# Moving the residual add of the attention stage from VectorE to GpSimd

## The edit

The add of `b_xa` to `h_all` leaves VectorE's part of the step and becomes the last thing that GpSimd does in its part of the same step, behind the second layer norm's factors and ahead of the eight indirect DMAs. GpSimd waits for `xa_done` and keeps its counter of finished work in order (`settle`). VectorE's wait at the end of the stage for all sums is dropped. The wait of `b_xa`'s next writer for the sum stays (`after(dve, sum_done, f - 1)`).

```diff
@@ GpSimd, part 5 of the step @@
                         settle(pool, s)
                         nc_g.tensor_tensor(rs2[c5][:, 1, :], rs2[c5][:, 0, :], nm2[:], ALU.mult).then_inc(rs2_done, 1)
+
+                        pool.wait_ge(xa_done, f + 1)
+                        settle(pool, s)
+                        hs = s.h[:, bass.ds(f * G, G), :]
+                        nc_g.tensor_tensor(hs, xa[c5][:], hs, ALU.add).then_inc(sum_done, 1)
 
                     if on(7):
                         pool.wait_ge(slot_done, z + 1)
@@ VectorE, part 5 of the step @@
                         stats(lambda t: xa[e][:, t, :], bn2, mv2[e], bn2_done, mv2_done, f)
-                        hs = s.h[:, bass.ds(f * G, G), :]
-                        V.tensor_tensor(hs, xa[e][:], hs, ALU.add).then_inc(sum_done, 1)
@@ VectorE, end of the stage @@
                 dve.wait_ge(counted, 1)
-                dve.wait_ge(sum_done, GROUPS)
```

## What the kernel has to compute

```python
def ffn(x, ...):
    x1 = layernorm(x, ln1_g, ln1_b)
    q, k, v = x1 @ wq, x1 @ wk, x1 @ wv              # 8 heads of 16
    attn_out = softmax(q @ k.T * dh ** -0.5) @ v @ wo
    x = x + attn_out                                  # b_xa in the kernel
    x2 = layernorm(x, ln2_g, ln2_b)
    ...                                               # top 2 of 64 experts
    return x + moe_out

h = h + ffn(_layernorm(h), ...)                       # h + x + moe_out
```

## Baseline

| | |
|---|---|
| median of 3 runs | 1436.3 us (1429.77 to 1437.98) |
| profiled execution: its own time | 1437.98 us |
| profiled execution: its span | 1436.3 us |
| busy PE / DVE / ACT / POOL, share of the span | 80% / 64% / 60% / 60% |
| the same from 400 to 900 us (500 us of the attention stage) | 445.23 / 434.67 / 392.42 / 366.29 us |
| mean granted TensorE clock | 0.936 |

### Its profile

One profiled execution on the slowest core, in us unless ns is written; L12 is line 12 of the kernel. 1 busy time (PEld: TensorE's weight loads), 2 busy tenths in 40 slices (PEclk: granted clock), 3 DMA queues, 4 the chain that ended last, 5 costly groups with the idle time before them and its releaser, 6 DMA issues. The chain is left out here.

```text
span 1436.3 us, 36055 instructions
## 1 busy us (share of the span) xinstructions
PE 1152.1 (80%) x11349; PEld 924.2 (64%) x11350; DVE 912.7 (64%) x2644; ACT 857.6 (60%) x1738; POOL 861.8 (60%) x1156
## 2 busy tenths in 40 slices
PE   0999999997888889998898998607898898888500
PEld 0688888885676677676667776406777787777500
DVE  2888888885578888888888888521222222223187
ACT  1777777775687888877778886303343434344265
POOL 6888877733327777777777776762253444443333
PEclk9999999999899999999999999658999999999855
DMA  7879888831001111111111111102535544435199
GB/s 209 273 249 278 264 263 259 262 110 67 2 31 62 60 53 53 53 58 51 47 43 38 41 38 40 37 19 87 176 105 166 181 150 143 154 99 192 63 363 330
DMA packets 112474, 185.56 MB, mean 129 GB/s; under 512 B 17287, under 2 KB 80310, under 8 KB 110256
## 3 DMA queue, kind: packets, MB, share of 16 engines
q1 hardware_dynamic: 87952, 134.75, 27.8%
q0 software_dynamic: 24352, 48.72, 11.4%
HBM read 92.00 MB, written 87.88 MB: 125 GB/s over the span
## 5 line engine op out<-in xcount | busy, mean ns | idle before, releaser
L643 POOL DMA_INDIRECT slots<-b_rows,b_sidx x256 | 257.9, 1008 | 92.1 <-issue 84.5
L1378 POOL DMA_INDIRECT back<-c_yl,c_dl x101 | 98.2, 972 | 162.3 <-DVE c_yl L1340 137.4
L1306 ACT ACTIVATE c_ht<-c_ph,c_b 128x128 f32<-128x128 f32 x256 | 73.0, 368 | 166.5 <-PE c_ph L1262 164.5
L214 POOL DMA_INDIRECT a_emb<-in_table,a_ids x128 | 143.4, 1120 | 44.6 <-issue 40.1
L982 DVE TENSOR_REDUCE b_mxp<-b_s 128x16 f32<-128x2048 f32 x64 | 146.7, 2293 | 17.4 <-PE b_s L682 17.3
L854 ACT ACTIVATE b_et<-b_s 128x2048 f32<-128x2048 f32 x64 | 119.2, 1863 | 4.0 <-PE b_s L697 4.0
L1298 ACT ACTIVATE c_htl<-c_ph,c_b 128x384 f32<-128x384 f32 (+2 forms) x132 | 75.8, 587 | 60.2 <-PE c_ph L1236 57.3
L697 PE MATMUL b_s<-b_qa,b_kp 32*128 32x128 f32 x2048 | 76.0, 285 | 41.2 <-DVE b_mxp L982 41.2
L1236 PE MATMUL c_ph<-c_xtl,w 128*128 128x384 f32 (+2 forms) x264 | 94.8, 510 | 15.7 <-DVE c_xtl L1331 14.9
L697 PEld LDWEIGHTS b_s<-b_qa,b_kp 32*128 32x128 f32 x2048 | 63.7, 188 | 59.3 <-DVE b_mxp L982 58.9
L1378 POOL DMA_INDIRECT back<-c_y,c_d x64 | 62.1, 971 | 63.0 <-DVE c_y L1354 49.8
(11 more groups left out here) (171 smaller groups left out, 3190.3 us busy)
## 6 DMA issues: line engine op xcount, KB each, us to landing
w<-in_w SPq DMA_DIRECT2D x64, 576.0 KB
slots<-a_zrow SPq DMA_DIRECT2D x64, 528.0 KB, 5.1
back<-b_zeros SPq DMA_DIRECT2D x16, 1024.0 KB, 3.9
d_got<-back SPq DMA_DIRECT2D x32, 512.0 KB, 5.5
out<-d_res POOLq DMA_DIRECT2D x32, 256.0 KB, 5.3
a_prev<-a_emb SPq DMA_DIRECT2D x32, 224.0 KB
a_next<-a_emb SPq DMA_DIRECT2D x32, 224.0 KB
c_x<-slots SPq DMA_DIRECT2D x64, 66.0 KB
```

Source lines behind the costliest of these rows:

```text
L214: nc.gpsimd.indirect_dma_start(emb[e % AHEAD][:, t, :], None, ins["table"], bass.IndirectOffsetOnAxis(ap=ids[:, e * G + t:e * G + t + 1], ...
L643: nc_g.indirect_dma_start(ins["slots"], bass.IndirectOffsetOnAxis(ap=sidx[:, 2 * (z * G + t) + kk:2 * (z * G + t) + kk + 1], axis=0), rows ...
L1306: nc.scalar.activation(ht0[b % 2][:, ch, :], p_h[b % 2][:, ch * P:(ch + 1) * P], ACT.Gelu_apprx_tanh, bias=b1[:, bass.ds(e * FC + ch, 1)]) ...
L1378: nc.gpsimd.indirect_dma_start(ins["back"], bass.IndirectOffsetOnAxis(ap=index, axis=0), rows, None, bounds_check=2 * TOKENS - 1, oob_is_e ...
```

## Measured

The edit cost 0.61% of the run time.

The changed kernel takes 1440.96 us (median of 7 runs, 1437.79 to 1444.96) against 1432.59 us for the kernel before in its runs beside it (median of 7, 1429.14 to 1437.98): the ratio is 1.0061, with a 95% interval of 1.0035 to 1.0089. It is slower, by 8.4 us between the medians.

What follows compares the result with a forecast made beforehand. The prediction took GpSimd's queue to bound the attention stage's step. It added 18 us for 26 full steps and about 6 us for the last ones, +24 us on 1436.3, to forecast 1460 us, range 1443 to 1482.

Steps and rivals of the forecast that it cites:

- GpSimd's own queue already takes a whole step: Attention stage: GpSimd's scatters, copies and factors fill the 17.31 us step, the only long gap, 0.67 us, being issue.
- VectorE's saving turns into waiting: Attention stage: the 0.66 us taken from VectorE ahead of b_qa gains nothing, as other engines must follow GpSimd's longer loop.
- The net growth of the step is 0.7 us: Attention stage: GpSimd's loop grows by 0.7 us to about 18.0 us; 26 full steps make 18 us.
- the 1.2 us assumed: GpSimd's queue in each attention step: the cost of the added 512-column add, with issue.
- the 1.0 to 1.1 us estimated: GpSimd's added two-input operation of 512 columns: its time without issue, estimated from the one-input copy's 0.61 to 0.63 us.
- the 0.5 us of relief assumed: GpSimd's small copy, 0.69 us and 0.19 undisturbed, would be stretched less often beside VectorE, giving back 0.5 us.
- The last steps add about 6 us: End of the attention stage, first norm over: around five last steps add up to 1.2 us each, about 6 us.
- The prediction's other way out: GpSimd's real loop is nearer 16 us, TensorE's chain gains 0.4 us in each of 32 steps: 1424 us; faster 0.09.

## Review

### Why the time rose by 8 us and not by 24

The main cause of the measured outcome: the add takes 1.28 us on GpSimd, where it took 0.66 us on VectorE, and GpSimd had only about half a microsecond of room in its step. After the change its queue sets the pace of the attention stage. In the 24 steps in which GpSimd has all its parts, the mean step grew from 17.41 to 17.87 us, and ScalarE waits for GpSimd's factors of the second norm in 20 of them (18.4 us), where before GpSimd ended no wait of another engine. A small extra operation on GpSimd, 0.20 us a step, shows it: in the changed kernel most steps grew by just that, from 17.78 to 17.83 us to 17.96 to 18.01, and the 24 together by 4.4 us; in the kernel before, the same operation cost 2.6 us in the 24 steps. In the time of the whole kernel it was 0.07% before (-0.15 to 0.29%), and after the change it took the ratio to the kernel before from 1.0061 to 1.0101, with intervals that overlap.

Point by point:

- **"GpSimd's own queue already takes a whole step": half right.** GpSimd's queue had no open wait, but it was not alone in setting the step. With the sum left out on both engines, and so with VectorE alone relieved, the kernel took 1422.84 us against 1433.22. The path through VectorE's add, its operation that makes b_qa, and TensorE, which waited for b_qa in 24 of 24 steps, had a part in it. Of the 0.66 us taken from VectorE the mean step gave back 0.25 us, and of 0.20 us put on GpSimd it paid 0.11. GpSimd ran in lock-step just under that path, stretched by VectorE's operations: undisturbed, its parts add up to 16.8 us (copies and factors 6.13, gap 0.67, scatters 10.02) of the 17.3, and with the sum left out the shortest steps took 16.83 us.
- **"VectorE's saving turns into waiting": right in the full steps, as far as the time goes.** With the same add done on GpSimd and VectorE's add kept as well, 24 steps took 429.8 us against 429.0 for the changed kernel. How is only in part shown: with both adds no engine waited for GpSimd by a semaphore, but VectorE's operation of 8 columns on b_far had a median of 624 ns against 159 before.
- **"The net growth of the step is 0.7 us": the term that was mis-sized; it is 0.46 us.** From the start of the last factor's operation to the first scatter it was 0.89 us in the mean and is 1.59 us, so GpSimd's queue grew by 0.71 us, not by the 1.2 us assumed: the operation is longer than the 1.0 to 1.1 us estimated, but the 0.67 us gap ahead of the first scatter shrank to 0.17 behind the add. The profile calls that gap "issue"; the runs fit work of GpSimd's sequencer that a long operation ahead of it hides, as with the add moved behind the scatters the gap was 0.67 us again. Of the 0.5 us of relief assumed, about half came: from start to start, the small copy gained 0.27 us in the mean and the large one 0.04, while the eight scatters lost 0.09 us together, mostly in the sixth, which often took 1.2 us instead of 0.97; what stretches it isn't shown. So the 24 steps cost 11.2 us where 18 were forecast for 26.
- **"The last steps add about 6 us": wrong, and the step of the prediction that failed.** From the 24 steps to the last scatter the kernel takes 96.7 us, 2.6 us less than before. There GpSimd has no first norm to do and had waited for VectorE's statistics, 5.0 us in three steps; after the change 1.6 us in one. So its add fits into room that is there: with the add on GpSimd as well as on VectorE these steps took 99.5 us, as against 99.3 before. That they got shorter fits VectorE's saved add, since with the sum left out on both engines they took 94.9 us, but 2.6 us is hardly more than such times differ by (97.4 us with a shorter add on GpSimd and VectorE's kept). The waits stood in the trace of the kernel before and were left out of the sum.

With the measured terms the sum is 11.2 less 2.6, +8.6 us, against the measured 8.4. That the two agree so closely is in part luck, as the ratio's interval spans 5 to 13 us and each trace is one execution.

The prediction's other way out, that the add fits into GpSimd's room and the time falls, had half of its premise right: VectorE's path took part in setting the step. But the room was about 0.5 us and the queue grew by 0.71.

GpSimd and VectorE also hold each other up over SBUF. With the add behind the scatters, VectorE's operation of 8 columns on b_slot had a median of 1.39 us, where in the kernel before it was 0.18 us, and in the step looked at it ended 0.06 us after GpSimd's add. The Trainium skill (SBUF — State Buffer, section "SBUF: two separate sides") says that a VectorE operation with two SBUF inputs and a GpSimd operation that reads SBUF exclude each other from the shared pair of ports: whichever starts first has it for its whole instruction. The trace agrees that one is held to the other's end, 1.45 us beside an add of 1.30, though by the records b_slot, the one held up, started 0.09 us before the add. In the changed kernel the add stands beside ScalarE's rows and VectorE's searches for maxima and its b_qa, which took 0.69 us beside it, and b_slot had a median of 0.17 us. Where the add stands therefore matters as much as the engine: the kernel took 1463.48 us with it behind the scatters, against 1440.96 ahead of them. How much of that is the gap, how much VectorE's delay and how much the clock (0.98 against 1.00 in the 24 steps) stays open.

### What to carry to other kernels

Before moving work to an engine with a low busy share, add up that engine's whole queue over one step, its issue gaps and stretched instructions with it. Here GpSimd was busy 60% of the span and had about half a microsecond free in 17.3. Find then, for each stretch of the stage, which engine waits for which, because the same move cost 11.2 us in the full steps and nothing in the last ones. Two engines can also be in lock-step without a semaphore wait between them: then relieving either gives only a part, here 0.25 us of 0.66. And look at what the other engine sharing SBUF with it runs at the place where the operation will stand.

### What the runs showed of the hardware

- A GpSimd add of 128x512 f32 took 1.28 us with two different tiles as inputs, and 1.04 us with the same tile twice; VectorE's took 0.66 us. The Trainium skill (GPSIMD Engine Reference, section 3.1) has 4497 ns on GpSimd for 2048 columns against 2293 on VectorE. A quarter of these, as an estimate, is 1.12 and 0.57 us: the ratio holds, and the measured times are somewhat longer.
- An "issue" gap can shrink behind a long operation: ahead of the first indirect scatter it was 0.67 us behind a short operation and 0.17 us behind one of 1.04 or 1.28 us.
- A memset of 4 columns on GpSimd took 0.11 us and added 0.04 us to its queue, while a tensor_scalar of 4 columns added 0.20.
